# A gather-and-Gram tower: two samples per Gram matmul, copied by VectorE, and one-hot rows of two tables per operation

**Profile.** One profiled execution on the slowest core, in us unless ns is written; L12 is line 12 of the kernel. 1 busy time (PEld: TensorE's weight loads), 2 busy tenths in 40 slices (PEclk: granted clock), 3 DMA queues, 4 the chain that ended last, 5 costly groups with the idle time before them and its releaser, 6 DMA issues.

```text
span 409.2 us, 14885 instructions
## 1 busy us (share of the span) xinstructions
PE 342.6 (84%) x6216; PEld 306.1 (75%) x6216; DVE 233.7 (57%) x702; ACT 204.6 (50%) x289; POOL 276.7 (68%) x295
## 2 busy tenths in 40 slices
PE   0667889898989899985989899896898989898685
PEld 0666679796979698884878779794897968796574
DVE  1959987671857267750767447680577608660221
ACT  2364553665555645554356534665237644656222
POOL 5777777777777777777777777777777777760000
PEclk9968999999989999899999989998899989999659
DMA  7998334223333324242332324233252333220000
GB/s 194 228 257 243 77 81 107 73 75 86 95 79 77 81 70 111 51 107 58 82 96 73 88 54 106 66 79 82 56 124 55 85 74 80 53 53 3 3 2 0
DMA packets 19119, 35.39 MB, mean 86 GB/s; under 512 B 7168, under 2 KB 8712, under 8 KB 19056
## 3 DMA queue, kind: packets, MB, share of 16 engines
q0 software_dynamic: 9216, 18.89, 19.3%
q1 hardware_dynamic: 9824, 15.52, 14.5%
q10 hardware_dynamic: 16, 0.01, 0.0%
HBM read 34.39 MB, written 0.01 MB: 84 GB/s over the span
## 4 chain that ended last, share of the span: by engine, by line
PE 51%; POOL 16%; issue 14%; ACT 8%; DVE 5%; DMA 4%; SPq 0%; POOLq 0%; ACTq 0%; DVEq 0%
PE et_ps L573 22%; POOL rows L295 16%; PE g_ps L494 9%; PE m_ps L533 8%; ACT et L379 5%; PE et_ps L563 4%; PE m_ps L544 4%; DVE one_hot L414 3%; DMA rows<-tbl_in,idx 2%; PE m_ps L553 2%; DMA idb<-ids_one_hot 1%; DMA et<-tbl_in 1%; DVE table_lo L404 1%; ACT zt_hi L354 1%; PE a_ps L516 1%
## 5 line engine op out<-in xcount | busy, mean ns | idle before, releaser
L295 POOL DMA_INDIRECT rows<-tbl_in,idx x288 | 275.8, 958 | 89.4 <-issue 81.1
L414 DVE TENSOR_SCALAR one_hot<-idb,first_row 125x256 fp32r<-125x256 int32 x512 | 159.2, 383 | 90.7 <-PE et_ps L573 86.4
L379 ACT COPY et<-et_ps 128x384 f32<-128x384 f32 (+1 forms) x128 | 123.5, 1031 | 94.9 <-PE et_ps L573 83.9
L573 PE MATMUL et_ps<-one_hot,table_hi 125*128 125x256 f32 x512 | 137.5, 304 | 25.9 <-DVE one_hot L414 15.3
L573 PE MATMUL et_ps<-one_hot,table_lo 125*128 125x256 f32 x512 | 132.0, 294 | 0.0
L573 PEld LDWEIGHTS et_ps<-one_hot,table_hi 125*128 125x128 f32 x512 | 103.9, 203 | 33.2 <-issue 25.4
L573 PEld LDWEIGHTS et_ps<-one_hot,table_lo 125*128 125x128 f32 x512 | 104.1, 203 | 0.0
L494 PE MATMUL g_ps<-et 128*27 128x26 f32 x4096 | 54.6, 193 | 16.9 <-issue 15.3
L494 PEld LDWEIGHTS g_ps<-et 128*27 128x27 f32 x4096 | 45.1, 106 | 29.3 <-issue 22.5
L563 PE MATMUL et_ps<-ident,rows 128*128 128x128 f32 x288 | 49.3, 283 | 8.4 <-ACT et L379 4.7
L337 ACT COPY gram<-g_ps 128x416 f32<-128x416 f32 x32 | 29.4, 918 | 31.2 <-PE g_ps L494 31.0
(11 more groups left out here) (46 smaller groups left out, 285.9 us busy)
## 6 DMA issues: line engine op xcount, KB each, us to landing
idb<-ids_one_hot SPq DMA_DIRECT2D x32, 256.0 KB
rows<-tbl_in,idx POOLq DMA_INDIRECT x288
et<-tbl_in SPq DMA_DIRECT2D x7, 448.0 KB
xt<-dense_t SPq DMA_DIRECT2D x8, 128.0 KB, 3.7
z<-w_z SPq DMA_DIRECT2D x2, 256.0 KB, 6.3
et<-w SPq DMA_DIRECT2D x1, 512.0 KB, 7.8
gram<-tbl_in SPq DMA_DIRECT2D x1, 448.0 KB
et<-tbl_in SPq DMA_DIRECT2D x7, 52.0 KB
```

Source lines behind the costliest of these rows:

```text
L295: nc.gpsimd.indirect_dma_start(out=rows[:, r, n, :], out_offset=None, in_=tables[GATHERED[k]], in_offset=bass.IndirectOffsetOnAxis(idx[par ...
L379: nc.scalar.copy(dst, src).then_inc(et_copied, 1)
L414: last = nc.vector.tensor_scalar(one_hot[n % 2][0:KP, k, :], idb[0:KP, n // 2 % ID_RING, n % 2, :], first_row[0:KP, 0:1], float(k), ALU.su ...
L573: last = nc.tensor.matmul(ps[:, n % 2 * CH:n % 2 * CH + CH], part[0:KP, n, k, :], one_hot[n % 2][0:KP, k, :], start=k == 0 and part is tab ...
```

**Old kernel.**

- median of 3 runs: 411.94 us (410.33 to 413.32)
- the profiled execution: 411.02 us, span 409.2 us
- mean granted TensorE clock: 0.937
- TensorE busy, matmul: 342.6 us (84%)
- TensorE busy, weight load: 306.1 us (75%)
- GpSimd busy: 276.7 us (68%)
- VectorE busy: 233.7 us (57%)
- ScalarE busy: 204.6 us (50%)
- chain that ended last: PE 51%, POOL 16%, issue 14%, ACT 8%, DVE 5%, DMA 4%

**Computes.**

```python
B, F, D = 2048, 26, 128
e = jnp.stack([tbl_f[ids[:, f]] for f in range(26)], axis=1)          # [B, 26, 128]
sd = jnp.einsum('bfd,bd->bf', e, dense)
ss = jnp.einsum('bfd,bgd->bfg', e, e)
iu, ju = jnp.triu_indices(F, k=1)
h = jnp.concatenate([dense, sd, ss[:, iu, ju], dense], axis=1)       # [B, 607]
h = jnp.maximum(h @ W_top1 + b_top1, 0.0)                              # 512
h = jnp.maximum(h @ W_top2 + b_top2, 0.0)                              # 256
y = h @ W_top3                                                        # 1
```

**Change tried.**

- A Gram matmul takes two samples: the 59 columns from the first sample's first row to the second's last are the weights, and both samples' 26 rows, 52 columns, move. A sample's fields stand 32 apart, 5 padding columns are cleared once. Two of its four blocks are the Gram matrices wanted. Outputs start at partition 0 or 64.
- VectorE, no longer ScalarE, copies the Gram matrices out, with four copies of 32 partitions for each of the 8 G steps.
- `et` is a ring of three tiles of 128 samples instead of two buffers of 256.
- A one-hot operation writes the rows of two tables (512 numbers for a partition instead of 256), each slice has its own semaphore count, and the ring holds 8 slices. The first four one-hot steps of a chunk stand in the stretch of the chunk before.
- Table loads are staged in four buffers instead of seven; all indices are loaded in two DMAs; every loop is unrolled.

```diff
+PHASE = [(step[0], int(step[1:])) for step in (
+    "T0 G4 O4 G5 T1 O5 G6 T2 O6 G7 T3 A0 A1 O7 T4 A2 A3 T5 Z0 Z1 Z2 G0 "
+    "T6 L0 G1 T7 G2 L1 G3 T8 O0 L2 T9 O1 T10 O2 L3 T11 O3").split()]
+def later(kind, n):
+    if kind == "O" and n < UNITS // 2:
+        return 1
+    return -1 if kind in "AZL" or kind == "G" and n >= G_STEPS // 2 else 0
+PLAN = [(kind, p + later(kind, n), n) for p in range(-1, NCH + 1) for kind, n in PHASE
+        if 0 <= p + later(kind, n) < NCH]
...
-                        for grp in range(n * GROUPS // G_STEPS, (n + 1) * GROUPS // G_STEPS):
-                            for q in range(4):
-                                b, c = (4 * grp + q) * FW, grp % G_GROUPS * F
-                                last = nc.tensor.matmul(g_ps[bank % 2][32 * q:32 * q + FW, c:c + F], e[:, b:b + FW],
-                                                        e[:, b:b + F], start=True, stop=True)
...
+                    for grp in range(G_GROUPS):
+                        for t in range(2):
+                            at = ((n % (G_STEPS // 2) * G_GROUPS + grp) * 2 + t) * PW
+                            last = nc.tensor.matmul(
+                                g_ps[n % 2][64 * t:64 * t + PW, grp * 2 * F:(grp + 1) * 2 * F],
+                                et_ap(tile, at, [[1, PW]]), et_ap(tile, at, [[32, 2], [1, F]]), start=True, stop=True)
...
-                        nc.scalar.copy(dst, src).then_inc(g_copied, 1)
...
+                    dst = gram[:, :].rearrange("p (f g) -> p g f", f=F)[:, n * G_GROUPS:(n + 1) * G_GROUPS, :]
+                    src = g_ps[n % 2][:, 0:G_GROUPS * 2 * F].rearrange("p (g s f) -> p g s f", s=2, f=F)
+                    for q in range(4):
+                        at = slice(32 * q, 32 * q + 32)
+                        last = nc.vector.tensor_copy(dst[at], src[at, :, q % 2, :])
+                    last.then_inc(g_copied, 1)
...
-                for k in range(KT):
-                    last = nc.vector.tensor_scalar(one_hot[n % 2][0:KP, k, :], idb[0:KP, n // 2 % ID_RING, n % 2, :],
-                                                   first_row[0:KP, 0:1], float(k), ALU.subtract, ALU.is_equal)
...
+                for k in range(half * KT // 2, (half + 1) * KT // 2):
+                    at = pair * KT + k
+                    wait(dve, oh_used, at - OH_RING + 1)
+                    nc.vector.tensor_scalar(one_hot[0:KP, at % OH_RING, :, :], idb[0:KP, pair % ID_RING, :, :],
+                                            first_row[0:KP, 0:1], float(k), ALU.subtract, ALU.is_equal)\
+                        .then_inc(oh_ready, 1)
...
-            with pool.Fori(1, NCH // 2) as pair:
-                gathers(2 * pair, 0)
-                gathers(2 * pair + 1, 1)
+            for i in range(NCH * TR_SLOTS):
...
+                wait(pool, t_done, i - ROW_RING + 1)
+                apart(pool)
+                tile, j = divmod(i, TR_HALF)
+                for n in range(TR_TABLES):
+                    k = j * TR_TABLES + n
+                    nc.gpsimd.indirect_dma_start(
+                        out=rows[:, i % ROW_RING, n, :], out_offset=None, in_=tables[GATHERED[k]],
+                        in_offset=bass.IndirectOffsetOnAxis(idx[:, tile * NG + k:tile * NG + k + 1], 0))\
+                        .then_inc(rows_in[i % ROW_RING], 16)
```

More of the change, by code:

```diff
@@ L41 @@
 SPLIT = KP // 16 * 16
[L52 to L58, removed]
+PW = 32 + FW
+TILE_W = 128 // 2 * PW
+ET_TILES = 3
+PHASE = [(step[0], int(step[1:])) for step in (
[5 more added lines that the diff above has]
+    return -1 if kind in "AZL" or kind == "G" and n >= G_STEPS // 2 else 0
 TR_TABLES = 3
@@ L61 @@
 TR_SLOTS = TILES * TR_HALF
+PAIRS = NO // 2
+UNITS = NO
 G_STEPS = 8
+G_GROUPS = GROUPS // G_STEPS
 ID_RING = 2
+OH_RING = KT
 ROW_RING = 8
+STAGES = 4
 LANDED = 16 * TR_TABLES
-G_BANKS = 4
-G_GROUPS = GROUPS // G_BANKS
 A_BANKS = -(-F // 8)
+PLAN = [(kind, p + later(kind, n), n) for p in range(-1, NCH + 1) for kind, n in PHASE
+        if 0 <= p + later(kind, n) < NCH]
+STARTED = [x for x in PLAN if x[0] == "T" or x[0] == "O" and x[2] % 2 == 0]
+EMPTIED = {(kind, c, n - n % 2 if kind == "O" else n): i for i, (kind, c, n) in enumerate(
+    x for x in PLAN if x[0] == "T" or x[0] == "O" and x[2] % 2 == 1)}
+SLOT = {x: i for i, x in enumerate(STARTED)}
 PACKS = [(i // 8, (i, i + 2), i // 4 * 4 + 1 + i % 2) for i in range(F - 2) if i % 4 < 2] + \
@@ L81 @@
 W_LOADS = 16 * (KZ + 6)
+W_READY = 3 + 2 * (1 + KZ)
 def z_inputs():
@@ L100, in wait @@
 def wait(eng, sem, value):
-    if not isinstance(value, int) or value > 0:
+    if value > 0:
         eng.wait_ge(sem, value)
@@ L194, in apart, with et_ap @@
             eng.sem_inc(waits_apart, 1)
[L196 to L216, removed]
+        def et_ap(tile, at, dims):
+            a = et[:, tile % ET_TILES * TILE_W + at:]
+            return bass.AP(a.tensor, a.offset, [a.ap[0]] + dims)
@@ L218, in _, with et_fields @@
+        def et_fields(tile, f, n):
+            return et_ap(tile, f, [[1, n], [PW, 64], [32, 2]])
         @block.sync
         def _(sp):
[L220 to L242, removed]
+            def load_ids(pair):
+                wait(sp, oh_ready, (pair - ID_RING + 1) * KT)
+                c, i = divmod(pair, PAIRS)
+                src = ids_one_hot[c:c + 1, 2 * i:2 * i + 2, :]
+                sp.dma_start(idb[:, pair % ID_RING, :, :], src.broadcast_to([128, 2, CH]))\
+                    .then_inc(idb_in[pair % ID_RING], 16)
@@ L243, in _, with load_dense @@
+            def load_dense(c):
+                wait(sp, xt_copied, c - 1)
+                wait(sp, x_split, c - 1)
+                sp.dma_start(xt[c % 2][:, :], dense_t[:, c * CH:(c + 1) * CH]).then_inc(xt_in[c % 2], 16)
+            first = TILES * NG
+            sp.dma_start(idx[:, 0:first], ids_gather[:, 0:first]).then_inc(idx_in[0], 16)
+            load_ids(0)
             for n, f in enumerate(ONE_HOT):
[L244 to L248, removed]
+                if n >= STAGES:
+                    sp.wait_ge(table_lo_done, n - STAGES + 1)
@@ L252, in _ @@
                 if n == 1:
[L253 to L264, removed]
+                    sp.dma_start(idx[:, first:], ids_gather[:, first:]).then_inc(idx_in[1], 16)
+                    load_ids(1)
+                if n == STAGES - 1:
+                    load_dense(0)
+                    load_dense(1)
+                    for k in range(KZ):
+                        src = w1_z[(k - 1) * 128:k * 128, :] if k else w1_dense[0:D, :]
+                        sp.dma_start(w1_raw[k], src).then_inc(w_in, 16)
+                    sp.dma_start(b1s[:, :], b1).then_inc(w_in, 16)
+                    sp.dma_start(b2s[:, :], b2).then_inc(w_in, 16)
+                    sp.dma_start(w3s[:, :], w3).then_inc(w_in, 16)
+            load_ids(2)
+            sp.wait_ge(table_lo_done, STAGES + 2)
             sp.dma_start(w1_again, w1_dense[D:, :]).then_inc(w_in, 16)
+            sp.dma_start(w1_raw[KZ], w1_z[(KZ - 1) * 128:, :]).then_inc(w_in, 16)
             sp.dma_start(w2_raw.rearrange("p (k n) -> p k n", n=H2), w2.rearrange("(k p) n -> p k n", p=128))\
                 .then_inc(w_in, 16)
[L268 to L273, removed]
+            for pair in range(3, NCH * PAIRS):
+                load_ids(pair)
+                if pair % PAIRS == 0 and pair // PAIRS >= 2:
+                    load_dense(pair // PAIRS)
         @block.gpsimd
@@ L282, in _ @@
                                     base=0, pattern=[[-1, 128]], channel_multiplier=1).then_inc(consts, 1)
[L284 to L301, removed]
-            with pool.Fori(1, NCH // 2) as pair:
-                gathers(2 * pair, 0)
-                gathers(2 * pair + 1, 1)
+            pool.wait_ge(idx_in[0], 16)
+            for i in range(NCH * TR_SLOTS):
+                if i == TR_SLOTS:
+                    pool.wait_ge(idx_in[1], 16)
+                wait(pool, t_done, i - ROW_RING + 1)
[7 more added lines that the diff above has]
+                        .then_inc(rows_in[i % ROW_RING], 16)
         @block.scalar
@@ L311, in table_hi_part @@
                 nc.scalar.copy(table_hi[0:KP, n], table[n][0:KP]).then_inc(table_hi_done, 1)
-            for n in range(3):
+            for n in range(STAGES):
                 table_hi_part(n)
-            def phase(p, par):
-                if lookup(p):
-                    if isinstance(p, int) and p == 1:
+            for kind, c, n in PLAN:
+                if kind == "O" and n == 0:
+                    wait(act, g_done, (c - 1) * G_STEPS + G_STEPS // 2)
+                    if c == 1:
@@ L381, in _ @@
-            phases(act, phase)
+                        act.wait_ge(w_ready, W_READY)
+                    act.wait_ge(xt_in[c % 2], (c // 2 + 1) * 16)
+                    for t in range(TILES):
+                        src = xt[c % 2][:, t * 128:(t + 1) * 128].rearrange("d (u s) -> d u s", s=2)
```

(203 more changed lines are left out.)

237 lines of the change are left out of this document (18 added, 219 removed).

**Forecast.** GpSimd's gather pace was taken to bound the steady part. Catching up at the end (7 to 8 us) and a missing issue stall in the tail (1 to 2 us) gave 411.9 - 9.4 = 402.5 us, range 397 to 412.

**Outcome.** Run time went up by 19.2%.

The changed kernel takes 492.95 us (median of 10 runs, 490.50 to 496.48). The kernel before took 413.96 us beside it (10 runs, 410.33 to 416.11). The ratio is 1.192, 95% interval 1.187 to 1.197: 79 us slower.

A forecast was written before the change was run, and what follows sets the result against it.

The forecast's parts named there:

- 256 copies at about 266 ns, 68 us more ... about 300 us of work, which still fits: VectorE over the whole kernel: the added Gram copies cost 68 us, total work about 300 us, which still fits.
- the one-hot rows, said to give back little: VectorE's one-hot operations: the change was to save little time on them; no separate size given.
- only GpSimd's pace counts in the steady part: Steady part: GpSimd's 45 us a chunk sets the pace, so work taken off TensorE and ScalarE gains nothing there.
- leaves their number and work alone: GpSimd's 288 gathers: unchanged in number and work, 1.26 us apart, so the last rows still land near 368 us.
- the 54.6 us of Gram matmuls stay about the same: TensorE's Gram matmuls: records fall from 4096 to 2048 with twice the columns moving, time stays about 54.6 us.
- The rival named as the strongest way to a slower kernel: 64-wide column groups overlap less: Gram doubles, plus 55 us on TensorE, about 420 us; slower by over 1%: 0.10.
- The catch-up of 7 to 8 us at the end: End of the gathers: with one-hot steps half a chunk early, TensorE catches up, minus 7 to 8 us.
- the tail is about even: Tail: four G steps with four VectorE copies each (4.3 us) replace four half-steps and their ScalarE copies, about even.

**Why the prediction was wrong.**

The prediction was 402.5 us, range 397 to 412; measured were 493 us. The direction was wrong.

**The main cause is the four small Gram copies per G step on VectorE.** They take 2.15 us together (4 x 522 ns, and the gaps), 133.5 us in all. VectorE makes its operations in the written order and gives TensorE two things, the one-hot rows and the emptied Gram banks. With 4.0 us for each pair of the two it falls behind in that stretch, and the turning of the Gram matrices waits about 3.6 us in every chunk; behind that wait TensorE's granted clock was 0.51 for 3.2 us (1.2 GHz), where it had been 1.00. With one-sample matmuls, whose results one copy of 128x208 takes out, the kernel ran in 433.6 us and a chunk took 47.6 us; with the same matmuls but four copies of 32x208, 489.5 us and 54.6 us a chunk (47.7 in the kernel before). These 56 us are most of the 79 lost. Some 27 of them are that wait, and some 24 are matmuls that lasted longer at a lower granted clock (0.864 against 0.925).

**The step that failed: "256 copies at about 266 ns, 68 us more ... about 300 us of work, which still fits".** It failed in three ways.
- The size. 266 ns was the mean of a group of 14 shapes, with 4 to 208 numbers per partition. Listed by shape, its own copy of 208 numbers took 357 ns before the change, and the new copies took 522. The term was 133.5 us, not 68.

```profile
L450 DVE COPY z<-a_ps 64x208 f32<-64x208 f32 x8 | 2.9, 357 | 19.0 <-PE a_ps L506 19.0
```

- The total. VectorE's 321.5 us is near the forecast of 300 by luck: the one-hot rows, said to give back little, gave back 50 us (159.2 to 109.5), which hid most of the missing 65.
- The conclusion. That total is only 66% of the span. But a sum over the kernel doesn't tell whether it fits: where Gram steps and one-hot steps alternate VectorE was busy 7.6 of 7.8 us, and there TensorE needs it twice.

**That only GpSimd's pace counts in the steady part did not hold.** After the change a chunk took 54.8 us and GpSimd waited 43.7 us in all for a full ring. It was doubtful for the kernel before too: there a chunk began every 47.7 us on TensorE, where GpSimd's gathers needed 45, and TensorE waited only 3.7 us in all for rows. Gathers also became longer, 1065 instead of 958 ns, which the prediction took as fixed ("leaves their number and work alone"). In the kernel with both Gram parts undone cutting the long one-hot operations brought gathers back from 1047 to 998 ns without moving the time (428.9 and 429.3 us), so this was not what cost the time there.

**That the 54.6 us of Gram matmuls stay about the same was too low.** They took 73.6 us. Behind the copies this hardly showed: going back to one-sample matmuls with the four copies kept gave only 3.5 us (493.0 to 489.5), at a lower granted clock (0.864 against 0.903). The rival named as the strongest way to a slower kernel, Gram work doubled on TensorE, thus grew by a third instead of doubling, and was not the main cause. With three of four copies left out from the second chunk on, and the two-sample matmuls kept, the kernel ran in 447.8 us.

**The catch-up of 7 to 8 us at the end never came.** With the one-hot steps earlier, TensorE was to finish the last rows closer behind their gathers. Before, the last transposes start some 10 us behind the end of the last gather (376.3 against 366.8 us); after, some 25 us behind it (454.8 against 429.2). With both Gram parts undone they start 2 us behind it, but because that gather ended late, at 392.6 us: with shorter one-hot operations it ended at 378.5 us, and the last transposes stayed at 395.0. So the gathers did not set that time.

**That the tail is about even missed by 3 us.** From the last transposes to the end it took 35.8 us, and 32.9 before. Four G steps at 2.1 us of copies each pace it; TensorE waited 1.3 and 1.8 us for them there.

Moving the four copies to ScalarE gave 460.2 us. Taken against the kernel before that ran beside each, about 30 of the 79 us hang on VectorE being the engine that makes the copies. About 34 more lie between that kernel and the one with both Gram parts undone (428.9 us): four copies and two-sample matmuls, also where VectorE is free of them. The order of steps, the rings, the staging and the one-hot form together account for the last 16 us; which of them was not separated.

**What to carry to other kernels.**

A packing that saves matmuls is paid at the copy out of PSUM: count the copies of a step and their numbers per partition, not the bytes, and take the duration from a row of one shape. Then lay the work of the copying engine beside the stretch where it alternates with its other duty; an engine at 66% of the span can still be the limit there. If another engine waits for the last copy of a stage, one may try that copy ahead of one-hot rows that are needed later; no run here did. And take the pace of a pipeline from the starts of its chunks on each engine, not from the engine that shows no gap.

**What the runs showed of the hardware.**

The time of these copies goes by the numbers per partition and not by the partitions: on VectorE 128x208 took 526 ns and 32x208 took 522 ns, and on ScalarE 544 and 523. Four copies of a quarter of the partitions cost four times one copy. The Trainium skill, page "VectorE: DVE Perf Modes", section "Why `tensor_reduce` can't reduce along partition axis", calls each of the 128 partition lanes of VectorE an independent pipeline along the free dimension; the two durations on VectorE agree.

The same 208 numbers took 357 ns in the copy of the Gram features and 522 in the Gram copy. The latter writes neighbouring numbers 64 elements apart; whether this is the reason was not tested.

Gathers were lengthened by VectorE's long one-hot operations. In the changed kernel 56 of 288 gathers lasted over 1.05 us, and one-hot operations overlapped them for 1.33 us on average, the others for 0.08. With 256 numbers per operation instead of 512, in the kernel with both Gram parts undone, gathers over 1.05 us fell from 71 to 14. The Trainium skill, page "SBUF — State Buffer", section "SBUF: two separate sides", describes a port pair that VectorE and GpSimd share, and that a VectorE operation in a two-port mode or a GpSimd operation, whichever starts first, holds for its whole instruction while the other is blocked. The traces agree in that longer VectorE operations lengthen gathers (mean 1047 ns with the long, 998 with the short). But no run shows the mode of these operations, and the 274 gathers of up to 1.05 us in the kernel with short ones had a median of 0.94 us though one-hot operations overlapped them for 0.48 us on average, so not every overlap costs time.

After a 4.1 us stretch with 0.5 us of matmuls the granted clock was 0.51 for the next 3.2 us, where it had been 1.00 before the wait. The first one-hot matmuls after it lasted 0.41 to 0.56 us instead of 0.28.
